# Attention in 51-row heads: two heads in the partition halves, tokens in halves, maxima's rows by DMA

### Which function is being tuned?

```python
qkv = (x @ qkv_w + qkv_b).reshape(Bx, Tx, 3, H, HD).transpose(2, 0, 3, 1, 4)   # H 16, HD 8
q = _apply_rotary(q, rope)
k = _apply_rotary(k, rope)
scores = jnp.einsum('bhqd,bhkd->bhqk', q, k) * scale
scores = jnp.where(causal_mask, -jnp.inf, scores)
attn = jax.nn.softmax(scores, axis=-1)
out = jnp.einsum('bhqk,bhkd->bhqd', attn, v)
return out.transpose(0, 2, 1, 3).reshape(Bx, Tx, Dm) @ out_w + out_b
...
x = x + _L0_attn_ref(_layernorm(x), qkv_w, qkv_b, out_w, out_b)
x = x + _L0_ffn_ref(_layernorm(x), w_freq_real, w_freq_imag, bias)   # fft, matrix, inverse fft: one real 128x128 matrix
```

### What does the change do?

The heads are held in 51 rows (3 for the maximum, 48 for products), one head in partitions 0 to 50 and another in 64 to 114, and each score matmul uses a 64x64 quarter of the array. The causal mask is added by matmuls of its own. Work goes in nine batches: the low half of the tokens for four quads of heads, then the high half, the last quad's high half in two parts. The first batch takes its maxima from float32 rows (one copy of q for each head, the other heads' rows scaled by 0). The parts go straight to their rows by DMA from SBUF to SBUF; the rows of the maxima go through a staging tile and four DMAs for the six batches that are not DIRECT. The first half's rotary table is made on the chip from 8 rows. Output projection and feed-forward matrix are multiplied beforehand, and low queries are finished while high ones run. The order of each engine is written out as a list.

```diff
-HPG = 4
-HG = H // HPG
+SIDES = 2
+R = P // SIDES
+HG, HPG = SIDES, H // SIDES
+BATCHES = [(g, 0, (0, 1, 2, 3)) for g in range(QUADS)] + [(g, 1, (4, 5, 6, 7)) for g in range(QUADS - 1)]
+BATCHES += [(QUADS - 1, 1, (6, 7)), (QUADS - 1, 1, (4, 5))]
+DIRECT = (0, NB - 2, NB - 1)
...
+SETS = [((0, 1), 3), ((3,), NB - 2), ((2,), NB - 1)]
...
+            def load_rows(sp, b):
+                n = len(BATCHES[b][2])
+                sp.wait_ge(staged[b], 1)
+                for c in range(SIDES):
+                    for e in range(2):
+                        sp.dma_start(row_places(b, c)[:, e, :], stage[PARTS * n * c:PARTS * n * (c + 1), b, e * QB:(e + 1) * QB]).then_inc(rows_in[b], 16)
...
             for a in range(PARTS):
-                sp.wait_ge((k_part0, k_part1, k_cut)[a], 1)
-                sp.dma_start(*to_products(kparts[:, 0], a, k_scr[0], K_SLOTS[a])).then_inc(k_out[0], 16)
+                sp.wait_ge((k_part0, k_part1, k_part2)[a], 1)
+                for slot in range(SLOTS):
+                    if K_PART[slot] == a:
+                        for c in range(SIDES):
+                            sp.dma_start(*k_rows(0, slot, c)).then_inc(k_in[0], 16)
...
             def max_scores(u):
+                for x, k0, n, col in pieces:
+                    for c in range(SIDES):
+                        for e in range(2):
+                            j = 2 * g + e
+                            if b < F32_BATCHES:
+                                lhs, rhs = qm[R * c:R * (c + 1), j, queries(b, x)], kprod[R * c:R * (c + 1), 0, 0, k0:k0 + n]
+                            else:
+                                lhs, rhs = qs[R * c:R * c + ROWS, half, j, queries(b, x)], kb[R * c:R * c + ROWS, j, k0:k0 + n]
+                            mm = pe.matmul(ps[R * e:R * (e + 1), bank + c, col:col + n], lhs, rhs,
+                                           start=(c, e) not in opened, stop=True, skip_group_check=True)
...
+            def turned_scores(n):
+                for e, kt, x, w, col in pieces:
+                    at = queries(b, x).start
+                    for c in range(SIDES):
+                        for kh in range(2):
+                            keys = kb[R * c:R * c + ROWS, 2 * g + e, kt * P + kh * QB:kt * P + (kh + 1) * QB]
+                            last[c] = pe.matmul(ps[QB * kh:QB * (kh + 1), banks[c], col:col + w], keys,
+                                                qs[R * c:R * c + ROWS, half, 2 * g + e, at:at + w],
+                                                start=(c, kh) not in opened, stop=True, skip_group_check=True)
```

More of the change, by code:

```diff
@@ L42 @@
 QT = NQ // P
-BANK = 512
 HALF = T // 2
 HT = TILES // 2
+HQ = HT * QB
+BANK = 512
 PARTS = 3
-MASK0, MAX0 = 0, QB
+MAX0 = 0
 PART0 = MAX0 + PARTS
-K_PART = [0, 0, 0, 1, 2, 1]
-Q_PART = [2, 1, 0, 0, 0, 1]
+K_PART = [0, 0, 0, 1, 1, 2]
+Q_PART = [2, 1, 0, 0, 1, 0]
 SLOTS = len(K_PART)
 ROWS = PART0 + SLOTS * HD
[L54 to L60, removed]
+SEL_ROWS = ROWS
+assert ROWS <= R
+VC = HD + 1
+VQ = 32
 EPS = 1e-5
@@ L63 @@
 NEG = -1e38
[L70 to L91, removed]
@@ L99 @@
+PR = 16
 S_RING = 3
 M_RING = 2
[L104 to L125, removed]
@@ L128 @@
[L128 to L137, removed]
@@ new lines @@
+RING_AT, S_AT, S_READER, PV_AT = {}, {}, [], {}
+for _w in PE_ORDER:
+    if _w[0] in "mt" or (_w[0] == "a" and _w[1] > 0):
+        RING_AT[_w] = len(RING_AT)
+    elif _w[0] == "s":
+        for _c in range(SIDES):
+            S_AT[("s", _w[1], _c)] = len(S_READER)
+            S_READER.append(("e", _w[1], _c))
+    elif _w[0] == "r" or _w in (("a", 0), ("o", 0)):
+        S_AT[_w] = len(S_READER)
+        S_READER.append(_w)
+    elif _w[0] == "p":
+        PV_AT[_w[1:]] = len(PV_AT)
+RING_LIST = sorted(RING_AT, key=RING_AT.get)
@@ L160, in sem @@
             return ctx.enter_context(nc.semaphore(name))
[L163 to L171, removed]
+        ident_n = sb("ident_n", [P, 2, D])
+        ident, mffn = ident_n[:, 0, :], ident_n[:, 1, :]
+        wo_n = sb("wo_n", [P, 2, D])
+        wo, won = wo_n[:, 0, :], wo_n[:, 1, :]
+        wqk = sb("wqk", [P, 4, D])
+        wv = sb("wv", [P, D])
+        cols = sb("cols", [P, 5])
+        bqk, bv = cols[:, 0:4], cols[:, 4:5]
+        jm = sb("jm", [P, JM])
+        base = sb("base", [HD, 2, HALF])
+        eye8 = sb("eye8", [HD, HD])
+        spread = sb("spread", [HD, P])
+        rope = sb("rope", [P, 2, T])
+        mask_k = sb("mask_k", [P, P], BF16)
+        mask_q = sb("mask_q", [P, QB], BF16)
+        identb = sb("identb", [P, P], BF16)
+        late = sb("late", [P, 5, D])
+        dc, dsn, dns, wr, wi = (late[:, j, :] for j in range(5))
+        dc0 = sb("dc0", [P, D])
+        wot = sb("wot", [P, D])
         biases = sb("biases", [P, 2, D])
@@ new lines, in build @@
+        xb_done = sem("xb_done")
+        ring_filled, max_read = sem("ring_filled"), sem("max_read")
+        comb_done, mcut_done, mcut_last = sem("comb_done"), sem("mcut_done"), sem("mcut_last")
+        s_filled, exp_done = sem("s_filled"), sem("exp_done")
+        staged = {b: sem(f"staged{b}") for b in range(NB) if b not in DIRECT}
+        rows_in = [sem(f"rows_in{b}") for b in range(NB)]
+        pv_done, oraw_done = sem("pv_done"), sem("oraw_done")
+        attn_done, summed, fed = sem("attn_done"), sem("summed"), sem("fed")
@@ new lines, in k_rows, with q_rows, queries, s_wait @@
+        def k_rows(half, slot, c):
+            return kb[slot_rows(slot, c), :, half * HALF:(half + 1) * HALF], kparts[R * c:R * (c + 1), half, K_PART[slot], :]
+        def q_rows(half, slot, c):
+            return (qs[slot_rows(slot, c), half, :, :].rearrange("r j t -> r (j t)"), qparts[R * c:R * (c + 1), half, Q_PART[slot], :])
+        def queries(b, x):
+            at = x * QB - BATCHES[b][1] * HQ
+            return slice(at, at + QB)
+        def s_wait(pe, at):
+            if at >= S_RING:
+                what, *n = S_READER[at - S_RING]
+                if what == "e":
+                    pe.wait_ge(exp_done, EXP_READ[("e", *n)])
+                elif what == "r" and n[0] not in DIRECT:
+                    pe.wait_ge(staged[n[0]], 1)
+                elif what == "r":
+                    pe.wait_ge(rows_in[n[0]], 2)
+                elif what == "a":
+                    pe.wait_ge(aT_done[0], 1)
+                else:
+                    pe.wait_ge(low_copied, 1)
+            return S_BANK[at % S_RING]
@@ new lines, in set_columns, with cut_maxima, row_places, copy_rows @@
+        def set_columns(n):
+            return [(j, k * P) for k, j in enumerate(SETS[n][0])]
+        def cut_maxima(b):
+            n = len(BATCHES[b][2])
+            return mcut[:, b, 0:SIDES * PARTS * n].rearrange("p (c a x) -> p c a x", c=SIDES, a=PARTS)
+        def row_places(b, c):
+            g, half, xs = BATCHES[b]
+            at = queries(b, xs[0]).start
+            return qs[R * c:R * c + PARTS, half, 2 * g:2 * g + 2, at:at + len(xs) * QB]
+        def copy_rows(copy, b, c):
+            n = len(BATCHES[b][2])
+            turned = ps[:, S_BANK[S_AT["r", b] % S_RING], :].bitcast(BF16)
+            if b not in DIRECT:
+                return copy(stage[0:SIDES * PARTS * n, b, :], turned[0:SIDES * PARTS * n, 0:P]).then_inc(staged[b], 1)
+            return copy(row_places(b, c).rearrange("a e (x q) -> a e x q", x=n),
+                        turned[R * c:R * c + PARTS, 0:n * P].rearrange("a (x e q) -> a e x q", x=n, e=2)).then_inc(rows_in[b], 1)
@@ new lines, in last_k, with cut_max @@
+            def last_k(half):
+                pool.wait_ge(k_part1, half + 1)
+                pool.tensor_tensor(kparts[:, half, 2], krest[:, half], kparts[:, half, 1], ALU.subtract).then_inc(k_part2, 1)
+            def cut_max(b):
+                g, half, xs = BATCHES[b]
+                n = len(xs)
+                if half == 0:
+                    pool.wait_ge(max_read, MAX_READ["m", LAST_UNIT[b]])
+                else:
+                    pool.wait_ge(comb_done, b - QUADS + 1)
+                m, r = negm[:, b, :, 0:n], mrest[:, b, :, 0:n]
+                cut = [cut_maxima(b)[:, :, a] for a in range(PARTS)]
+                done(pool.tensor_copy(cut[0], m))
+                done(pool.tensor_tensor(r, m, cut[0], ALU.subtract))
+                done(pool.tensor_copy(cut[1], r))
+                pool.tensor_tensor(cut[2], r, cut[1], ALU.subtract).then_inc(mcut_done, 1)
@@ new lines, in _ @@
+            pool.wait_ge(dc0_done, 1)
+            rest_k(1)
+            rest_q(1)
+            cut_max(1)
+            last_q(1)
+            last_k(1)
+            pool.wait_ge(xo_in, 16)
+            pool.wait_ge(pre_read, 3)
+            pool.tensor_tensor(xb[:], xo[:], bo.rearrange("p (o d) -> p o d", o=1).to_broadcast([P, QT, D]), ALU.add).then_inc(xb_done, 1)
+            for b in range(2, SPLIT_BY_DVE_FROM):
+                cut_max(b)
+            finish_low(pool, done)
+            for n in range(1, len(SETS)):
+                root(pool, n)
```

(136 more changed lines are left out.)

1202 lines of the change are left out of this document (559 added, 643 removed), and 9 rows, old and new, of tables (ACT_TEXT, PE_TEXT).

### What does the profiler show before the change?

How to read it: one execution, slowest core, us unless ns; L and a number is a source line. 1 busy time by engine, 2 the same in 40 slices (tenths; PEclk the granted TensorE clock), 3 DMA queues, 4 the chain that set the end, 5 groups by cost and what they waited for, 6 DMA issues and landing times.

```text
span 130.9 us, 2622 instructions; the slowest of 8 cores (117.8 to 130.9 us)
## 1 busy us (share of the span) xinstructions
PE 118.2 (90%) x1063; PEld 59.9 (46%) x1063; DVE 73.2 (56%) x142; ACT 71.1 (54%) x133; POOL 20.2 (15%) x43
## 2 busy tenths in 40 slices
PE   6934995999999999989989999999999999899961
PEld 2413351326232214546645464655755565565631
DVE  0575089954014026589998889976877721101461
ACT  3063313521332430146985657987889889967450
POOL 8992007000000000100501010202011020000000
PEclk9998699955555555899999999999999999999999
DMA  3999999906039635836930000000000000000002
GB/s 83 182 160 230 155 167 234 277 13 183 6 113 207 130 93 172 180 84 166 205 95 9 0 0 5 0 0 5 0 5 0 0 5 0 0 5 0 0 0 80
DMA packets 6731, 10.63 MB, mean 81 GB/s; under 512 B 667, under 2 KB 4571, under 8 KB 6715
## 3 DMA queue, kind: packets, MB, share of 16 engines
q1 hardware_dynamic: 6721, 10.48, 35.2%
HBM read 8.45 MB, written 2.03 MB: 80 GB/s over the span
## 4 chain that ended last, share of the span: by engine, by line
PE 72%; DMA 10%; ACT 6%; DVE 3%; issue 2%; SPq 2%; POOL 2%; DVEq 0%; ACTq 0%; POOLq 0%
PE ps L547 16%; PE ps L602 13%; PE ps L490 11%; DMA rope<-in_rope 10%; PE ps L578 8%; PE ps L444 7%; PE ps L573 6%; PE ps L564 3%; ACT qd L805 2%; PE ps L510 1%; PE ps L466 1%; PE ps L611 1%; ACT pr L798 1%; PE ps L719 1%; DVE kprod L884 1%
## 5 line engine op out<-in xcount | busy, mean ns | idle before, releaser
L946 DVE TENSOR_REDUCE negm<-ps 128x1 f32<-128x512 f32 (+7 forms) x64 | 44.7, 751 | 16.7 <-PE ps L547 16.5
L798 ACT ACTIVATE pr<-ps 128x512 f32<-128x512 f32 x72 | 39.1, 600 | 10.3 <-PE ps L578 8.7
L573 PE MATMUL ps<-qd,kb 115*128 115x64 bf16 x128 | 20.8, 196 | 1.5 <-DVE qn L954 1.4
L547 PE MATMUL ps<-kb,qn 115*64 115x512 bf16 (+3 forms) x160 | 22.0, 347 | 0.0
L578 PE MATMUL ps<-qn,kb 115*128 115x320 bf16 (+6 forms) x112 | 21.6, 273 | 0.0
L444 PE MATMUL ps<-warm 128*128 128x512 bf16 x49 | 20.0, 501 | 1.2 <-DVE warm L863 1.2
L602 PE MATMUL ps<-pr,vpad 128*32 128x256 f32 (+7 forms) x288 | 20.0, 385 | 0.0
L573 PEld LDWEIGHTS ps<-qd,kb 115*128 115x128 bf16 x128 | 9.9, 97 | 10.6 <-ACT pr L798 4.2
L423 POOL CAST mcut<-negm 128x8 bf16<-128x8 f32 x8 | 1.6, 198 | 73.7 <-DVE negm L946 73.7
L547 PE MATMUL ps<-kb,qd 115*64 115x128 bf16 x128 | 12.4, 229 | 0.0
L764 ACT ACTIVATE kb<-ps,first 51x512 bf16<-51x512 f32 x8 | 5.5, 682 | 12.7 <-PE ps L490 12.7
(11 more groups left out here) (95 smaller groups left out, 112.0 us busy)
## 6 DMA issues: line engine op xcount, KB each, us to landing
kb<-in_mask_k SPq DMA_DIRECT2D x4, 512.0 KB, 7.5
kb<-k_scr SPq DMA_DIRECT2D x6, 192.0 KB
rope<-in_rope SPq DMA_DIRECT2D x2, 512.0 KB, 11.8
qd<-in_mask_q SPq DMA_DIRECT2D x4, 256.0 KB, 10.4
k_scr<-kparts SPq DMA_DIRECT2D x2, 288.0 KB, 3.8
qd<-q_scr SPq DMA_DIRECT2D x3, 192.0 KB
qn<-q_scr SPq DMA_DIRECT2D x3, 192.0 KB
pr<-in_x_keys SPq DMA_DIRECT2D x2, 256.0 KB, 4.2
```

The source lines that it names most:

```text
L547: mm = pe.matmul(ps[r * QB:(r + 1) * QB, bank + b, at:at + n], q[0:ROWS, h, x * QB:(x + 1) * QB], kb[0:ROWS, c // HALF, h, c % HALF:c % HA ...
L573: mm = pe.matmul(ps[:, bank, col:col + QB], keys, qd[0:ROWS, h, kt * QB:(kt + 1) * QB], start=first, stop=True, skip_group_check=True)
L798: act.activation(pr[:, at % P_RING, :], ps[:, S_BANK[S_AT[what, g, n] % S_RING], :], ACT.Exp, scale=SCALE).then_inc(s_read, 1)
L946: ins = dve.tensor_reduce(negm[:, g, p, x:x + 1], both[:, col:col + (x + 1) * P], AX_X, ALU.max, negate=True)
```

### How long did it take before?

| | |
|---|---|
| time, median of 3 (lowest to highest) | 134.1 us (132.33 to 134.47) |
| span of the profiled execution, slowest core | 130.9 us |
| spans of the 8 cores | 117.8 to 130.9 us |
| PE busy | 118.2 us (90%), 1063 matmuls |
| DVE busy | 73.2 us (56%), 142 instructions |
| ACT busy | 71.1 us (54%), 133 instructions |
| POOL busy | 20.2 us (15%) |
| chain that ended last, PE's share | 72% |

### Faster or slower?

The kernel now needs 7.8% less time.

| | before | after |
|---|---|---|
| time, median (lowest to highest) | 133.4 us (132.3 to 134.5) | 123.5 us (122.1 to 123.9) |
| span of the profiled execution | 130.9 us | 121.5 us |
| spans of the 8 cores | 117.8 to 130.9 us | 117.4 to 121.5 us |
| PE busy | 118.2 us | 91.1 us |
| PE idle (span less busy) | 12.7 us | 30.4 us |

The ratio is 0.922, with a 95% interval of 0.897 to 0.947. The change makes the kernel 10 us faster, where 25 us were forecast.

A forecast was written before the change was run, and what follows sets the result against it. The prediction took preparation up to 38.2 us, then PE's many short matmuls, then a serial tail as limits. Front, scores, tail and new transfers summed as 134.1 - 18 - 8 - 3 + 4 = 109 us, between 99 and 121.

The forecast's parts named there:

- the first maxima would start at about 20 us instead of 38 us: Front of the kernel: the first quad's maxima need no cut rows, so they start at about 20 us.
- these 18 us would come off the path: Front of the kernel: removing the selections and most of the table's transfer takes 18 us off the path.
- the new transfers would cost 4 us: Small DMAs for parts and batches of maxima make rows late at the switch to the second half: 4 us back.
- An issue was priced at 0.44 us: SP's queue: each new small transfer takes SP about 0.44 us to issue.
- a delay at one switch: At the switch to the second half: rows arrive late because of the new transfers, 4 us back.
- TensorE's shorter score work would give 8 us: Scores: 64-row, 64-column quarters halve streamed columns per head but need about twice the matmuls; 8 us of gain.
- the 20.8 us of the 128 matmuls on the diagonal: After the front, before the change: PE is the limit with short matmuls, the 64-column diagonal ones costing 20.8 us.
- maxima and exponentials would stay: Behind PE: maxima stay at 44.7 us on DVE and exponentials at 39.1 us on ACT.
- the tail would lose 3 us: Last 10 us, a serial tail: three quarters of the feed-forward work goes ahead or shrinks to one tile, 3 us.
- The low clock: Front, 40 to 50 us: TensorE's clock at 0.50; in the slower case it stays so another 10 us.
- the wrong theory: Experiments' rival, not the prediction's: the gain comes from the maxima's earlier start; without it, 131 us or more; no chance given.

The follow-up runs named there:

- two of the runs here: First maxima from cut rows instead of float32 rows, against the changed kernel: 135.9 us; the same with TensorE's and VectorE's lists also reordered: 132.6 us.

### Why was the prediction wrong?

The main cause of what was measured: the front of the kernel, all that stands before the turned scores' long stretch, no longer depends on TensorE at its low clock. Before, the slowest core did its selections, warm-ups and first maxima at clock 0.50 from about 26 to 52 us and began the turned scores at 59.07 us. Another core of the same execution, with the clock at its full level there, began them at 46.03 us and took 117.8 in place of 130.9 us, with everything behind that point equally long (61.98 us to the last product with v on all eight cores). In the changed kernel the selections are gone (16.1 us of TensorE's busy time) and the warm-ups fell from 20.0 to 8.5 us; the second batch's turned scores begin at 50.48 us, and the eight cores lie between 117.4 and 121.5 us. These 8.6 us are most of the 9.4 us between the two spans. The change therefore gains where the clock had been low, and next to nothing against a core of the kernel before that had kept it: 117.4 us for the fastest core after, at a mean clock of 0.902, and 117.8 us before. That the low clock cost the slowest core 13 us is shown by the two cores. That the shorter work in the front is what removed this cost is read from the traces, and how the 8.6 us divide between the selections, the warm-ups and the smaller rotary table is not known, for no run put one of them back.

SyncE's queue is what kept the gain at 10 us. In the front it replaced TensorE as the limit. In the stretch of the turned scores TensorE waits for rows that this queue brings, and the stretch takes 64.42 us in place of 61.98 us, although TensorE is busy for 56.56 us of it in place of 60.77 us.

- That the first maxima would start at about 20 us instead of 38 us was right: VectorE's first one starts at 21.6 instead of 39.1 us. That these 18 us would come off the path was wrong, and is the step that failed: 8.6 us came off it. Behind the first batch TensorE waits 6.67 us and VectorE 7.45 us for the first half's parts, and TensorE waits 6.21 us more for the second batch's rows, which land at 50.4 us. Without the float32 first batch, and with all lists freed so that the second half need not wait for it, the first maxima started at 34.6 us and the kernel took 121.8 us, no longer than with it. The start of the maxima was a visible event, and not the one that bound.
- That the new transfers would cost 4 us was too little, and is the second step that failed. An issue was priced at 0.44 us and took mostly 0.61 us for a part and 0.70 to 0.80 us for rows of maxima; the number of DMAs was nearly right. But they were taken as a delay at one switch, while they stand one behind the other in one in-order queue which holds the chain from 22.66 to 48.72 us, and each later batch of rows pays four issues and a landing again: 9.3 us of TensorE's waits are for these rows. With the 24 DMAs of the staged rows replaced by copies of ScalarE and VectorE the kernel took 116.7 us, 6.7 us less; with twelve more DMAs of 128 bytes each it took 8.1 us more. The Trainium skill, "DMA: Bandwidth & Descriptors", section Anatomy of one DMA, says of GpSimd's path that completion and not setup makes up most of a DMA's fixed cost. On SyncE's queue the trace of one DMA agrees narrowly: it landed 1.72 us after its issue began, of which the issue was 0.70 us. For 36 in a row the issues are what adds up.
- That TensorE's shorter score work would give 8 us was about right as a price, though the reading behind it was not: the 20.8 us of the 128 matmuls on the diagonal ran at the same time as the other turned scores, and all 240 of them took 23.5 us. The score work fell from 45.2 to 34.4 us, overlap counted once. With a second matmul of zero weights behind each bf16 score matmul, which raised it to 51.2 us, the kernel took 134.6 us, 11.1 us more, so that the 10.8 us are worth about 7 us, an estimate in proportion. In the changed kernel the waits for rows, and the clock, took them back: the granted clock was 0.72 from 50 to 60 us and 0.83 from 60 to 80 us, behind these waits, and 1.00 in both stretches with the rows placed by copies.
- That maxima and exponentials would stay was right: 43.6 us on VectorE (44.7 before) and 40.2 us on ScalarE (39.1).
- That the tail would lose 3 us was right. The last product with v ends at 114.9 us of 121.5 us; before, it ended at 121.1 us of 130.9 us. That is 6.6 us of tail after 9.8 us.
- The low clock was right for before, and it was the largest single item of the slowest core, 13 us; the forecast named it, and gave it no term of its own.

Still open: how much of the 123.5 us is owed to the 24 + 12 DMAs that bring the parts on SyncE's queue. No run made them fewer, and moving twelve to ScalarE's queue moved their cost: it saved 1.9 us with the staged rows, no more than the scatter, and lost 2.4 us without them. Open too is how the float32 first batch would do with all lists freed: the kernel that had them freed without it also had 4.7 us less of TensorE's busy time.

### What carries over to other kernels?

Where the time is that of the slowest of several cores, compare the cores of one execution before you price a change: here two cores with the same program differed by 13 us, all of it in front of the turned scores and at the lower clock, and that was more than the whole change gained. Do not add the busy times of groups that overlap. An event that comes 18 us earlier is worth 18 us only if what it feeds is free to use it; look for the next thing that the same data must wait for, here a queue that was already full. Count small DMAs as instructions of the engine that issues them, 0.6 to 0.8 us each here and in order, and put the few that a running loop waits for ahead of those that nobody needs yet, or replace them by copies. When an experiment takes one thing away and everything moves, look into each engine's list for what else stood behind it: two of the runs here seemed to prove the wrong theory until all four lists were freed.

### What did the runs show of the hardware?

- The issue of a DMA on SyncE's queue took 0.57 to 0.62 us for 128 bytes, mostly 0.61 us for 64 KB and 0.70 to 0.80 us for 1.5 KB, so that more bytes did not make it longer. Single ones took up to 3.34 us.
- Rows of 1.5 KB, from SBUF to SBUF, landed 1.72 to 1.75 us after their issue began, in every run that staged them.
- Matmuls in 64x64 quarters overlap well: the 608 that read the keys' operand took 29.3 us of busy time, 48 ns each, with a mean duration of 253 ns (432 of them) and 378 ns (176). Before, 528 in up to 115 rows took 45.2 us, 86 ns each.
- In one execution of the kernel before, TensorE's granted clock from about 26 to 52 us was 0.50 on the slowest core and 1.00 on another, and the spans differed by 13 us. Three selection matmuls took 1.40 us at the lower level and 0.76 us at the higher.
